# Queries ahead of the projection in each attention slot, with ScalarE's copies reordered to match

## What was changed

Within each slot PE computes the two groups of queries before the two halves of the projection, and the order in which the banks are taken follows. On ScalarE, from slot 2 on, the first query copy moves ahead of the exponent and the second right behind it; applying the norm moves behind both, the first of two weight chunks moves ahead of the projection's copy, and that copy is the last before the fills' copies. In slots 0 and 1 the query copies keep their place ahead of the fills.

```diff
@@ fill_order
     for j in range(NTT + 2):
-        if j >= 2:
-            order += [("p", j - 2, oc) for oc in range(2)]
         pair = j // 2 + 1
         if pair < NT:
             order += [("q", pair, 2 * (j % 2) + i) for i in range(2)]
+        if j >= 2:
+            order += [("p", j - 2, oc) for oc in range(2)]
         order += more_fills(j)
@@ TensorE
                     for e in turned_in(j):
                         turn_x(e)
-                    if j >= 2:
-                        project(j - 2, 0)
-                        project(j - 2, 1)
                     pair = j // 2 + 1
                     if pair < NT:
                         queries(pair, 2 * (j % 2))
                         queries(pair, 2 * (j % 2) + 1)
+                    if j >= 2:
+                        project(j - 2, 0)
+                        project(j - 2, 1)
@@ ScalarE
                         quant((CHUNK_END[j - 1] if j else NPRO) - 1)
+                    pair = j // 2 + 1
+                    if pair < NT and j >= 2:
+                        query_out(pair, 2 * (j % 2))
                     if j < NTT:
-                        if j >= 2 and j + 5 < NTT:
-                            apply(("q", j + 5))
                         exponent(j)
+                    if pair < NT and j >= 2:
+                        query_out(pair, 2 * (j % 2) + 1)
+                    if j >= 2 and j + 5 < NTT:
+                        apply(("q", j + 5))
                     for i, e in enumerate(turned_in(j)):
                         untwist_x(e)
                         ...
+                    if len(now) == 2 and j >= 2:
+                        quant(now[0])
+                    if pair < NT and j < 2:
+                        query_out(pair, 2 * (j % 2))
+                        query_out(pair, 2 * (j % 2) + 1)
                     if j >= 2:
                         project_out(j - 2)
-                    if len(now) == 2 and j >= 2:
-                        quant(now[0])
-                    pair = j // 2 + 1
-                    if pair < NT:
-                        query_out(pair, 2 * (j % 2))
-                        query_out(pair, 2 * (j % 2) + 1)
```

## The computation

```python
# x: (16, 2048, 1024); 16 heads of 64
def attn(x):
    q, k, v = split_heads(x @ Wqkv + bqkv)
    Ksel, Vsel = 64 keys and values per block of 64 queries, picked by `mapping`
    scores = einsum('bhnmd,bhnsd->bhnms', q[mrm] * 0.125, Ksel)   # masked
    sexp = exp(scores - max(scores))
    out = einsum('bhnms,bhnsd->bhnmd', sexp, Vsel) / (1e-06 + sum(sexp))
    return out @ Wproj + bproj

def ffn(x):                       # fp4: blocks of 16 are scaled and rounded to a grid
    gate, y = fp4_linear(x, w_gate), fp4_linear(x, w_up)
    return fp4_linear(silu(gate) * y, w_down)

xn = layernorm(x)
return x + attn(xn) + ffn(xn)
```

## The kernel as it stood

| | |
|---|---|
| time, median of 3 runs | 1512.8 us (1511.58 to 1519.42) |
| the profiled execution's own time | 1514.86 us |
| its span on the slowest core (core 4) | 1513.3 us |
| spans of the 8 cores | 1503.3 to 1513.3 us |
| PE busy over the span | 1325.0 us (88%) |
| VectorE (DVE) busy | 1167.8 us (77%) |
| ScalarE (ACT) busy | 924.7 us (61%) |

### Its profile

One profiled execution on the slowest core, in us unless ns is written; L12 is line 12 of the kernel. 1 busy time (PEld: TensorE's weight loads), 2 busy tenths in 40 slices (PEclk: granted clock), 3 DMA queues, 4 the chain that ended last, 5 costly groups with the idle time before them and its releaser, 6 DMA issues.

```text
span 1513.3 us, 29411 instructions; the slowest of 8 cores (1503.3 to 1513.3 us)
## 1 busy us (share of the span) xinstructions
PE 1325.0 (88%) x9561; PEld 748.8 (49%) x9681; DVE 1167.8 (77%) x1689; ACT 924.7 (61%) x1354; POOL 397.4 (26%) x473
## 2 busy tenths in 40 slices
PE   1752888887787789899999999999999999999996
PEld 0322555555455555455555555555455555555552
DVE  4547667988988966999999999997567777777753
ACT  2535667777777755566566666665555556555553
POOL 6324434554545330121221221212111111111100
PEclk9976999999999999999999999999999999999998
DMA  9968556999988938867767768768546666665745
GB/s 202 214 167 210 164 163 199 235 226 207 221 210 202 213 110 199 141 121 150 131 139 149 142 130 163 118 132 141 115 83 117 115 112 117 116 115 103 119 70 79
DMA packets 257998, 229.29 MB, mean 152 GB/s; under 512 B 204724, under 2 KB 210484, under 8 KB 257592
## 3 DMA queue, kind: packets, MB, share of 16 engines
q1 hardware_dynamic: 221792, 115.91, 35.6%
q0 software_dynamic: 28128, 90.33, 31.8%
q10 hardware_dynamic: 7928, 21.17, 4.1%
HBM read 128.22 MB, written 75.53 MB: 135 GB/s over the span
## 4 chain that ended last, share of the span: by engine, by line
PE 67%; issue 9%; DMA 8%; ACT 8%; DVE 5%; POOL 1%; ACTq 1%; SPq 0%; another core or an unknown queue 0%; DVEq 0%; POOLq 0%
PE acc L963 19%; PE psPV L943 19%; PE psS L935 13%; PE psT L935 6%; PE acc L802 3%; DMA xg<-xin,xidx 3%; PE acc L856 3%; DMA xgk<-xin,xidx 2%; ACT wki L974 2%; PE acc L788 1%; ACT po L1059 1%; PE acc L775 1%; ACT wc L978 1%; DMA Kb<-kd,kgi 1%; DVE wrow L1258 1%
## 5 line engine op out<-in xcount | busy, mean ns | idle before, releaser
L943 PE MATMUL psPV<-wuT,xqT 128*128 128x384 bf16 (+1 forms) x1632 | 303.7, 329 | 0.0
L963 PE MATMUL acc<-wdT,hqT 128*128 128x512 bf16 x1098 | 249.3, 381 | 6.3 <-DMA wdT<-wdq_dram 3.3
L943 PEld LDWEIGHTS psPV<-wuT,xqT 128*128 128x128 bf16 x1632 | 159.7, 98 | 110.6
L935 PE MATMUL psS<-wgT,xqT 128*128 128x384 bf16 (+1 forms) x1112 | 208.1, 330 | 2.7 <-ACT sg L1224 2.7
L963 PEld LDWEIGHTS acc<-wdT,hqT 128*128 128x128 bf16 x1152 | 112.9, 98 | 135.5 <-issue 6.8
L1228 ACT COPY su<-psPV 128x384 f32<-128x384 f32 (+1 forms) x224 | 111.2, 496 | 100.4 <-PE psPV L943 99.7
L802 PE MATMUL acc<-xnT,Wq_sb 128*128 128x256 bf16 x1024 | 129.4, 290 | 46.3 <-ACT po L1059 34.5
L1194 ACT ACTIVATE hki<-sg 128x1152 int16<-128x1152 f32 (+1 forms) x96 | 94.2, 982 | 103.6 <-DVE sg L1527 103.6
L935 PEld LDWEIGHTS psS<-wgT,xqT 128*128 128x128 bf16 x1112 | 108.7, 98 | 85.6 <-issue 3.1
L802 PEld LDWEIGHTS acc<-xnT,Wq_sb 128*128 128x128 bf16 x1024 | 104.4, 104 | 76.8 <-issue 59.3
L633 POOL TENSOR_SCALAR xr<-xst 128x1 f32<-128x1 f32 x32 | 7.3, 229 | 482.1 <-DVE xst L1342 481.3
(11 more groups left out here) (124 smaller groups left out, 2277.4 us busy)
## 6 DMA issues: line engine op xcount, KB each, us to landing
out<-pp POOLq DMA_DIRECT2D x52, 512.0 KB, 6.9
out<-po ACTq DMA_DIRECT2D x32, 512.0 KB
xb<-xin SPq DMA_DIRECT2D x32, 512.0 KB, 8.8
out<-xin POOLq DMA_DIRECT2D x32, 512.0 KB, 10.0
wrow<-wd SPq DMA_DIRECT2D x24, 384.0 KB
wrow<-wg SPq DMA_DIRECT2D x18, 512.0 KB
wrow<-wu SPq DMA_DIRECT2D x18, 512.0 KB
xq_dram<-xqT SPq DMA_DIRECT2D x20, 256.0 KB, 3.8
```

Of the source, the lines that this page charges most:

```text
L935: m = pe.matmul(psG[g % 3][:, 0:iw], xq[:, k, :], wgT[p][:, k, i0:i0 + iw], start=(k == 0), stop=(k == NKC - 1))
L943: m = pe.matmul(psV[g % 3][:, 0:iw], xq[:, k, :], wuT[p][:, k, i0:i0 + iw], start=(k == 0), stop=(k == NKC - 1))
L963: m = pe.matmul(psD[oc], hqT[u % 4][:, k, :], wrows, start=(u == G_START[n] and k == 0), stop=(u == G_LAST[n] and k == PB[p] - 1))
```

## Expected

VectorE, the fullest engine in the attention slots, was taken to bound them through its wait for scores: 17 us of 23.1 go, less 2 us for ScalarE, so 1512.8 - 15 = 1498 us, range 1487 to 1511.

## Timing with the edit

The kernel now needs 1.4% more time.

The changed kernel took 1540.07 us (median of 4 executions, 1526.78 to 1716.53), beside 1514.39 us of the kernel before: a ratio of 1.0141, with a 95% interval of 1.0082 to 1.0200. It is slower. Run again on another occasion it took 1530.43 us (median of 10) beside 1517.26 (median of 18), a ratio of 1.0049 (1.0024 to 1.0075). The medians are over all executions, the ratios over undisturbed ones alone: in others, such as the one of 1716.53 us, the cores of a die ran longer at a lower granted clock, there about 0.81. The profiled execution took 1539.67 us.

A forecast was written before the change was run, and what follows sets the result against it.

The forecast's parts named there:

- the queries would no longer wait for the projection's copy: PE in the attention slots: with queries first, no bank held by a late copy; wait was 32.3 us from 250 to 520 us.
- VectorE's wait for scores would fall from 23.1 to about 6 us: Attention slots, 250 to 520 us: scores start 3 to 4 us earlier; 8 waits keep 0.5 to 1 us each, 17 us go.
- the early slots, full on PE: Early slots, with two fills each: full on PE without the wait for the projection's copy, so they give nothing.
- the term for ScalarE's longer way to the projection's copy: ScalarE reaches the projection's copy later, which may cost PE time ahead of the fills; 2 us taken off.
- The way to the other side: ScalarE waits at first query copy, VectorE for rounded chunks: 1 us in 30 slots, 1543 us; slower by over 0.5%: 0.13.

## Looking back

### Why the prediction was wrong

The forecast was 1498 us, with a range of 1487 to 1511; measured were 1540.07 and, run again, 1530.43. The main cause of the slower time: on most cores PE's signal that the second query group is done reached ScalarE up to 3.6 us after the group had ended, while GpSimd's gathers of the next keys and values were under way. In the new order ScalarE stands at just that signal, with the norm, the tile copy, the weight rounding and the projection's copy behind it, and PE needs the bank for the projection's second half. ScalarE lost 10.5 to 43.0 us in this way on six of the eight cores, which took 1509.3 to 1538.1 us; the two cores that lost nothing took 1497.0 and 1492.0. With the gathers of keys and values left out of both kernels no signal held ScalarE for over 0.4 us, and the change gained: 1497.53 us against 1510.84.

Point by point:

- The step that the queries would no longer wait for the projection's copy held: PE's wait ahead of them, 32.3 us between 250 and 520 us of the slowest core before, fell to 1.9 us.
- The step that VectorE's wait for scores would fall from 23.1 to about 6 us, and the time by 15 us, held on cores without late signals: on core 3 it fell from 24.2 to 6.8 us, and the core's span from 1505.7 to 1492.0 us. On core 4 it was still 19.9 us. The short slots show the gain: three of the slots with one weight chunk went from 13.8, 13.7 and 15.1 us to 9.9 us each on core 3 (counted from one reduction of the scores to the next).
- The step that the early slots, full on PE, "give nothing" held on core 3 and failed where signals were late. The nine slots from the third on took 131.0 us on core 3 before and 131.8 after, but on core 4 135.9 before and 154.2 after. PE is nearly full there (51.56 us busy of the 60 from 160 us on, before), so a stop of ScalarE that holds a bank is hard to make up.
- The step that failed is the term for ScalarE's longer way to the projection's copy, 2 us taken off a gain of 17. It priced work and left out the time that a signal takes, as if PE's end were seen at once. On core 4 ScalarE lost 36.6 us at late signals, and PE then waited 20.6 us for the bank of the projection's second half, beside 4.8 us on core 3; core 4's way through the slots, from the first reduction of scores to the last, grew from 436.4 to 460.3 us.
- The way to the other side that was named, ScalarE held at a query copy ahead of its other work, 1 us in each of 30 slots, is what happened, but by the second copy instead of the first, by a late signal instead of PE's matmuls, and on some of the cores only. That its 1543 us lies so near the 1540.07 measured is luck. The mark of late signals was faint in the trace of before: ScalarE lost 8.2 and 14.7 us at late signals on cores 4 and 5, nothing on cores 0 to 3.

In the old order the gathers fell beside the projection's halves, which ScalarE came to later anyway. One slot of the kernel before, around the gathers:

```profile
354.25 1.89 PE L856 MATMUL acc<-Wp_sb,atT 128*128 128x512 bf16 x8
...
355.64 1.06 POOL L603 DMA_INDIRECT Kb<-kd,kgi  x1 [1.84 <-DVE smax L1303]
...
357.00 0.96 POOL L603 DMA_INDIRECT Kb<-kd,kgi  x1 [0.30 <-issue]
...
358.27 1.73 POOL L611 DMA_INDIRECT Vb<-vd,vgi  x1 [0.30 <-issue]
```

The projection ended at 356.14, and ScalarE reached its copy at 359.07, so a signal up to 2.9 us late would have cost nothing there. But that slack was not needed: the signal is on record at 356.15. A count says the same for most slots. It takes cores 4 to 7 from 150 to 600 us, and the groups at whose end the three gathers of a slot had been issued (the first not over 3.6 us before the end, the last not over 0.3 us behind it). How late a signal can have been is bounded by its record or by the copy that needed it, whichever came first:

| kernel and group | groups | at most 0.12 us late | at most 1.0 us late | shown over 0.3 us late |
|---|---|---|---|---|
| before, projection's second half | 77 | 40 | 73 | 1 |
| changed, second query group | 74 | 4 | 28 | 68 |
| changed with the gathers held back, projection's second half | 26 | 20 | 26 | 0 |

So the old order was not spared by slack alone: beside the same gathers its signals were seldom late by much, and slack of up to 1.0 us can have hidden the rest. The gathers are needed for the lateness, since without them it is gone, but they are not enough, and what else it takes is open. It is not the kind of group alone: in the changed kernel on core 0 a first half of the projection ended at 484.32 us and its signal is on record at 489.16 only.

Two runs bound what can be said. With the gathers held back behind the second query copy the lateness went (ScalarE lost 0.4 to 0.8 us per core), yet the kernel took 1547.8 us; on core 5, for one, PE waited 42.5 us for keys that landed late. With the second query copy moved behind the norm and the tile copy, signals stayed late but ScalarE no longer stood at them, and the cores lay between 1495.1 and 1511.4 us; PE waited 33.6 us for that copy on a core without late signals. Whether that kernel is quicker than the one before is open.

### What to carry to other kernels

Moving one engine's groups within a slot also changes which of them ends beside another engine's transfers. Before an in-order engine is made to stand at such a group, see what else is in flight at that moment and what stands behind the wait. Where one program runs on eight cores, compare the cores before the averages: this change sped up two and slowed the others, and why could not be read off the program's order. And a row whose releaser comes after the instruction that should have released it is worth a look at single events.

### What the runs showed of the hardware

With indirect gathers of GpSimd just issued, a PE signal could arrive microseconds after its group's modelled end, with other engines running on (2.42 us in the slot shown, where the next signal then came 0.10 us behind it; 4.84 us in another, on core 0). The gathers alone did not do it: beside them, the projection's second half in the kernel before was shown over 0.3 us late in 1 of 77 cases on cores 4 to 7, the second query group of the changed kernel in 68 of 74. In the traces with the gathers in their own place cores 4 to 7 met late signals each time, cores 0 and 1 to any extent only once, cores 2 and 3 hardly ever (0.4 us at most).

The Trainium skill, Perfetto Trace Analysis, section "Tensor Engine Instruction (MATMUL, LD_WEIGHTS)", says that a matmul's end in the profile is an estimate and that the signal goes out after PSUM has acknowledged the writes. The trace agrees where the signal is prompt (192.37 us modelled, 192.38 on record); on the late ones, 2.42 us, no run here tells whether the acknowledgement or the way of the signal was late.

Cores with late signals also have fewer updates of semaphores on record (in the changed kernel 13,342 to 14,116 on the six, over 15,000 on the two quick ones). With the gathers held back, cores 4 to 7 still had 13,747 to 14,131 and hardly any late signals, so a thin record does not by itself mean late signals. But each core that lost over 2 us has a thin record (before the change 13,363 and 13,131 on cores 4 and 5), and whether signals would be as late in an execution without a record, no run here shows.
